# The tail between the last transformer layer and the experts, cut into five token groups that pass through all its stages one behind the other

## What was changed

x is loaded once into a buffer of its own (`XR`, in the memory that the layers' transposed activations held) while the last layer still runs, and VectorE adds it to X group by group inside that layer (`residual`). The weights of the GNN and the gate are loaded as soon as their memory is free. After the layer the five groups go through the tail one behind the other: VectorE does `gnn(g)` (bias, leaky relu, sum, statistics, Newton steps, normalizing) and then `route(g - 1)`; TensorE does `gn(g + 1)`, `zf_t(g)`, `positions(g - 1)`, `logits(g)`; GpSimd scatters a group's five tiles once it is routed. The gate's bias matmul and the exponential are done once for each group. Four of the five stores of x to the output now stand ahead of the first expert's weight loads. The last layer's statistics after its second half, which nothing read, are gone.

```diff
@@ -80,6 +80,7 @@
     QN_AT = range(NF - 3, NF)
+    RES_AT = range(8, 14, 2)
     RING = 4
@@ -216,8 +217,7 @@
         SKF = SKV[:, :, :, :].rearrange("p k a d -> p (k a d)")
-        xr = lambda b: b[0:P, 0:2 * TG * D].bitcast(f32).rearrange("p (j n) -> p j n", j=TG)
-        XR = (QS[:, :, :], xr(HHB[:, :]), xr(HLB[:, :]))
+        XR = ZB[0:P, 0:2 * T * D].bitcast(f32).rearrange("p (t n) -> p t n", t=T)
         lg = lambda n: SKF[0:P, n * T * EX:(n + 1) * T * EX].rearrange("p (t e) -> p t e", e=EX)
@@ -248,7 +248,7 @@
-        EFT = KVH[:, :, :, :].rearrange("p k a d -> p (k a d)").bitcast(f32)[:, 0:4 * P].rearrange("p (b n) -> p b n", b=2)
+        EFT = [b[:, :].bitcast(f32).rearrange("p (j n) -> p j n", j=TG) for b in (QTB, Z2B)]
         BSI = QTB[0:CT_, :].bitcast(i32)[:, 0:NCT * RW // 2].rearrange("p (j n) -> p j n", j=NCT)
@@ -272,6 +272,15 @@
         YE = SKV[0:CT_, :, :, :].rearrange("p a k d -> p (a k) d")
+        def gn_out(j):
+            return (PA[0], PA[0], PA[1], PA[1], PH[0])[j][0:P, j % 2 * D:j % 2 * D + D]
+        def lg_out(g):
+            return PC[g % 2][0:P, 0:TG * EX].rearrange("p (t e) -> p t e", e=EX)
+        def pos_out(g):
+            return PC[g % 2][0:P, 128:128 + TG * EX].rearrange("p (t e) -> p t e", e=EX)
@@ -479,16 +488,15 @@
             weights(L - 1, final=True)
-            sp.wait_ge(y_mm, L * T + 1)
+            sp.wait_ge(stage_free, L + 1)
             for n, (dst, src) in enumerate(((GNW, A["L0_gnn_W"].rearrange("(k p) n -> p k n", p=128)),
...
                 sp.dma_start(dst, src).then_inc(late_in, 16)
+            sp.wait_ge(q_mm, L * T)
             for g in range(G):
-                if g >= 3:
-                    sp.wait_ge(xt_done, (G - 3) * TG)
-                spread(sp, XR[g % 3], x_t[:, g * TG:(g + 1) * TG, :], P, xr_in)
+                spread(sp, XR[:, g * TG:(g + 1) * TG, :], x_t[:, g * TG:(g + 1) * TG, :], P, xr_in)
@@ -508,14 +516,18 @@
+            def store(g):
+                sp.wait_ge(xt_done, (g + 1) * TG)
+                spread(sp, o_t[:, g * TG:(g + 1) * TG, :], X[:, g * TG:(g + 1) * TG, :], P, out_done)
+            for g in range(G - 1):
+                store(g)
             sp.wait_ge(gn_mm, T)
...
             sp.dma_start(ERF.rearrange("p (e d) -> p e d", e=EX), A["ffn_rows"].rearrange("e r d -> r e d")).then_inc(eb_in, 16)
-            for g in range(G):
-                sp.wait_ge(xt_done, (g + 1) * TG)
-                spread(sp, o_t[:, g * TG:(g + 1) * TG, :], X[:, g * TG:(g + 1) * TG, :], P, out_done)
+            store(G - 1)
             sp.wait_ge(scattered, 16 * T)
@@ -626,18 +638,15 @@
-            pool.wait_ge(x2_done, L * T + 1)
-            for g in range(G):
-                pool.wait_ge(xr_in, 96 if g < 3 else 32 * G)
-                pool.tensor_tensor(XR[g % 3], XR[g % 3], X[:, g * TG:(g + 1) * TG, :], ALU.add).then_inc(xr_sum, 1)
+            pool.wait_ge(xr_sum, G)
             pool.iota(ROW[:, :, RW - 2:RW].bitcast(f32), [[P, T], [0, 1]], base=-N, channel_multiplier=1,
                       allow_small_or_imprecise_dtypes=True).then_inc(tok_done, 1)
             pool.wait_ge(tok_done, 1)
-            pool.wait_ge(route_done, 1)
-            pool.wait_ge(row_done, T + 1)
             pool.wait_ge(zero_in, 16 * ZD)
             for t in range(T):
+                if t % TG == 0:
+                    pool.wait_ge(route_done, t // TG + 1)
+                    pool.wait_ge(row_done, 2 * (t // TG + 1))
                 pool.indirect_dma_start(out=BUF, out_offset=bass.IndirectOffsetOnAxis(ap=SIX[:, t:t + 1], axis=0),
@@ -843,18 +852,22 @@
+            def gate_exp(g):
+                act.wait_ge(top_done, g + 1)
+                act.activation(L2[:, g * TG:(g + 1) * TG, :], L2[:, g * TG:(g + 1) * TG, :], ACT.Exp).then_inc(es_done, 1)
             for g in range(G):
+                if g >= 2:
+                    act.wait_ge(lg_mm, g - 1)
                 for j in range(TG):
                     t = g * TG + j
                     act.wait_ge(tf_mm, t + 1)
-                    if t >= 2:
-                        act.wait_ge(lg_mm, t - 1)
-                    act.activation(EFT[:, t % 2, :], PT[t % 2][:, 0:2 * P], ACT.Copy).then_inc(tf_done, 1)
+                    act.activation(EFT[g % 2][:, j, :], PT[t % 2][:, 0:2 * P], ACT.Copy).then_inc(tf_done, 1)
+                if g >= 1:
+                    gate_exp(g - 1)
                 act.activation(ROW[:, g * TG:(g + 1) * TG, 0:D], (ZN, ZN2)[g % 2][:, :, :], ACT.Copy).then_inc(row_hi, 1)
+            gate_exp(G - 1)
             act.sem_inc(er_done, 2)
-            act.wait_ge(top_done, 1)
-            act.activation(L2, L2, ACT.Exp).then_inc(es_done, 1)
@@ -930,7 +943,8 @@
             LN = NEWTON + 2
-            ONCE = LN + 1 + NEWTON + 1 + 2 * G + LN + 1 + 15
+            TAIL = G * (2 + LN + 16)
+            ONCE = LN + 1 + NEWTON + 1 + TAIL
@@ -1126,12 +1140,12 @@
-            def x2(g, it, j):
+            def x2(g, it, j, final):
                 dve.wait_ge(y_mm, it * TG + j + 2)
                 dve.scalar_tensor_tensor(tile(g, j), PA[(j + 1) % 2][0:P, 0:D], 1.0 / WS, tile(g, j),
                                          ALU.mult, ALU.add).then_inc(x2_done, 1)
-                if j >= 1:
+                if j >= 1 and not final:
                     dve.wait_ge(x2_done, it * TG + j + 1)
@@ -1147,10 +1161,18 @@
+            def residual(g):
+                dve.wait_ge(xr_in, 32 * G)
+                dve.wait_ge(x2_done, ((L - 1) * G + g + 1) * TG + 1)
+                dve.tensor_tensor(X[:, g * TG:(g + 1) * TG, :], X[:, g * TG:(g + 1) * TG, :], XR[:, g * TG:(g + 1) * TG, :],
+                                  ALU.add).then_inc(xr_sum, 1)
             def body(l, g, it, final, first=False, last=False, ahead=True):
                 if not first and not final:
                     z1_stats(g - 1, it - 1)
                 for u in range(2 * NF):
+                    if final and not ahead and u in RES_AT[:1 if last else G - 2]:
+                        residual(G - 2 if last else RES_AT.index(u))
                     if not first and not final and u in ZS_AT:
@@ -1175,7 +1197,7 @@
                 for j in range(TG):
-                    x2(g, it, j)
+                    x2(g, it, j, final)
                     if j == TG - 1 and not last:
@@ -1411,73 +1433,77 @@
-            cf = Chain(dve, d_head, 0, 2 * G + LN + 1 + 15, after=LN + NEWTON + 2)
+            cf = Chain(dve, d_head, 0, TAIL, after=LN + NEWTON + 2)
             dve.wait_ge(late_in, 64)
-            dve.wait_ge(x2_done, L * T + 1)
-            for g in range(G):
+            residual(G - 1)
+            def gnn(g):
                 V = (ZN, ZN2)[g % 2]
+                c = slice(g * TG, (g + 1) * TG)
+                if g >= 2:
+                    dve.wait_ge(row_done, 2 * (g - 1))
+                    dve.wait_ge(tf_mm, (g - 1) * TG)
+                dve.wait_ge(gn_mm, (g + 1) * TG)
                 for j in range(TG):
                     t = g * TG + j
-                    dve.wait_ge(gn_mm, t + 1)
-                    dve.scalar_tensor_tensor(V[:, j, :], PA[t % 2][0:P, 0:D], DO[:, t:t + 1], GNB, ALU.mult, ALU.add).then_inc(gn_read, 1)
+                    dve.scalar_tensor_tensor(V[:, j, :], gn_out(j), DO[:, t:t + 1], GNB, ALU.mult, ALU.add).then_inc(gn_read, 1)
                 dve.wait_ge(gn_read, (g + 1) * TG)
                 cf(dve.scalar_tensor_tensor(V[:, :, :], V[:, :, :], 0.2, V[:, :, :], ALU.mult, ALU.max))
-                dve.wait_ge(xr_sum, G if g >= 3 else g + 1)
-                cf(dve.tensor_tensor(X[:, g * TG:(g + 1) * TG, :], XR[g % 3], V[:, :, :], ALU.add))
+                cf(dve.tensor_tensor(X[:, c, :], X[:, c, :], V[:, :, :], ALU.add))
                 dve.sem_inc(xt_done, TG)
-                fill(g)
+                fill(0)
                 for t in range(g * TG, (g + 1) * TG):
                     ins = dve.bn_stats(ST0[:, t, :], X[:, t, :])
-            cf(ins)
-            fill(G)
-            for t in range(T):
-                ins = dve.bn_aggr(MV0[:, t, :], ST0[:, t, :])
-            cf(ins)
-            newton(cf, MV0[:, :, 1], EPS, DNT, DNI)
-            for g in range(G + 1):
-                if g >= 2:
-                    dve.wait_ge(row_done, (g - 1) * TG)
-                    dve.wait_ge(row_hi, g - 1)
-                    dve.wait_ge(tf_mm, (g - 1) * TG)
-                for j in range(TG * (g < G)):
+                cf(ins)
+                fill(1)
+                for t in range(g * TG, (g + 1) * TG):
+                    ins = dve.bn_aggr(MV0[:, t, :], ST0[:, t, :])
+                cf(ins)
+                newton(cf, MV0[:, c, 1], EPS, DNT[:, :, c], DNI[:, c])
+                for j in range(TG):
                     t = g * TG + j
-                    dve.tensor_scalar((ZN, ZN2)[g % 2][:, j, :], X[:, t, :], MV0[:, t, 0:1], DNT[:, 0, t:t + 1], ALU.subtract,
```

(147 more changed lines are left out.)

## What the kernel has to compute

```python
def reference(x, src, dst, ...):
    xn = _layernorm(x)                                      # (3125, 256)
    x = x + _L0_gnn_ref(xn, edges, W, b) + _L0_mix_ref(xn)  # mix: 4 transformer layers, linear attention
    return x + _L0_ffn_ref(_layernorm(x), ...)              # 8 experts, top 1, 256 -> 1024 -> 256

def _L0_gnn_ref(x, edge_index, W, b):
    h = x @ W                                               # self loops are added to the edges
    norm = dinv[src] * dinv[dst]
    out = segment_sum(norm[:, None] * h[src], dst) + b
    return leaky_relu(out, 0.2)

def _L0_ffn_ref(h, gate_w, gate_b, w1, b1, w2, b2):         # T = 3125, E = 8
    C = ceil(1.25 * T / E)
    probs = softmax(x @ gate_w + gate_b)
    idx = argmax(probs); prb = probs[idx]
    one_hot = jax.nn.one_hot(idx, E)
    pos = (cumsum(one_hot, axis=0) * one_hot).sum(-1) - 1   # place in the expert's buffer
    kept = pos < C
    buf[idx, pos] = x                                       # kept tokens only
    y = relu(buf @ w1 + b1) @ w2 + b2                       # per expert
    return y[idx, pos] * (prb * kept)
```

## Baseline

| | before |
|---|---|
| median of 3 runs | 1816.25 us (1809.27 to 1816.91) |
| the profiled execution, its own time | 1816.26 us |
| its span | 1814.5 us |
| PE busy / PE weight loads | 1478.3 us (81%) / 1197.3 us (66%) |
| DVE busy | 1243.7 us (69%) |
| ACT busy | 770.4 us (42%) |
| POOL busy | 685.8 us (38%) |
| mean granted TensorE clock | 0.913 |
| chain that ended last, by engine | PE 53%, DVE 18%, issue 9%, ACT 6%, POOL 2% |

### Profiler output for the unedited kernel

One profiled execution on the slowest core, in us unless ns is written; L12 is line 12 of the kernel. 1 busy time (PEld: TensorE's weight loads), 2 busy tenths in 40 slices (PEclk: granted clock), 3 DMA queues, 4 the chain that ended last, 5 costly groups with the idle time before them and its releaser, 6 DMA issues.

```text
span 1814.5 us, 36066 instructions
## 1 busy us (share of the span) xinstructions
PE 1478.3 (81%) x11875; PEld 1197.3 (66%) x11875; DVE 1243.7 (69%) x3713; ACT 770.4 (42%) x1702; POOL 685.8 (38%) x821
## 2 busy tenths in 40 slices
PE   4876789899787989989799899788999847249996
PEld 4654667788565878766677778457888737237774
DVE  7458778786567878757678785668777465426775
ACT  6554345553233434434144453324454302236663
POOL 2001434445200444440034445003555330447887
PEclk9999899999897999989799999889999975569998
DMA  5002412112110222221011112101222513154541
GB/s 127 1 24 81 146 47 57 54 55 64 54 49 4 59 57 58 59 82 48 2 45 56 53 56 71 38 1 38 63 61 68 87 29 119 36 153 138 150 110 27
DMA packets 70819, 114.62 MB, mean 63 GB/s; under 512 B 20290, under 2 KB 50822, under 8 KB 70648
## 3 DMA queue, kind: packets, MB, share of 16 engines
q0 software_dynamic: 33936, 68.55, 13.9%
q1 hardware_dynamic: 36712, 43.97, 8.3%
HBM read 97.25 MB, written 17.78 MB: 63 GB/s over the span
## 4 chain that ended last, share of the span: by engine, by line
PE 53%; DVE 18%; issue 9%; ACT 6%; POOL 2%; DVEq 1%; DMA 1%; SPq 0%; POOLq 0%; ACTq 0%
PE PA L1574 24%; PE PH L1574 15%; PE PC L1821 3%; ACT HFB L750 2%; DVE HLB L1527 2%; PE PC L1673 1%; POOL dispatched L641 1%; DVE ZN L951 1%; PE PT L1710 1%; PE PC L1803 1%; DVE HLB L1126 1%; PE PA L1953 1%; PE PT L1644 1%; ACT HHB L747 1%; PE PT L1731 1%
## 5 line engine op out<-in xcount | busy, mean ns | idle before, releaser
L611 POOL DMA_INDIRECT GB<-node_table,IB x400 | 392.1, 980 | 91.2 <-issue 73.3
L1574 PE MATMUL PH<-Z2B,W1H 128*128 128x250 f16 (+2 forms) x1536 | 348.0, 315 | 31.7 <-DVE Z2B L1117 17.9
L609 POOL TENSOR_TENSOR PPAD<-PPAD 128x1 f32<-128x1 f32 x200 | 48.0, 240 | 678.1 <-PE PC L1821 667.8
L1574 PE MATMUL PA<-W2H,HHB 128*125 128x256 f16 (+1 forms) x928 | 253.4, 273 | 1.0
L1574 PE MATMUL PA<-W2H,HLB 128*125 128x256 f16 (+1 forms) x928 | 252.9, 273 | 0.0
L1574 PE MATMUL PA<-W2L,HHB 128*125 128x256 f16 (+1 forms) x928 | 252.9, 273 | 0.0
L1574 PE MATMUL PH<-Z2B,W1L 128*128 128x375 f16 (+2 forms) x768 | 241.0, 314 | 0.0
L1574 PEld LDWEIGHTS PH<-Z2B,W1H 128*128 128x128 f16 x1536 | 141.5, 99 | 120.4 <-ACT HFB L750 33.2
L747 ACT ACTIVATE HHB<-PH,B1C 128x375 f16<-128x375 f32 (+1 forms) x320 | 168.0, 525 | 76.2 <-PE PH L1574 75.0
L736 ACT ACTIVATE Z2B<-PT 128x250 f16<-128x250 f32 x100 | 34.5, 379 | 375.9 <-PE PT L1731 375.6
L1126 DVE TENSOR_TENSOR HLB<-HFB,HHB 128x375 f16<-128x375 f32 (+1 forms) x320 | 151.6, 482 | 27.0 <-ACT HFB L750 26.5
(11 more groups left out here) (307 smaller groups left out, 3505.9 us busy)
## 6 DMA issues: line engine op xcount, KB each, us to landing
AB<-in_L_ffn_w SPq DMA_DIRECT2D x8, 1024.0 KB, 9.8
ZB<-in_L_ffn_w SPq DMA_DIRECT2D x8, 1024.0 KB, 8.7
GB<-node_table,IB POOLq DMA_INDIRECT x400, 2.8
SW<-in_L_mix_W SPq DMA_DIRECT2D x4, 1024.0 KB, 7.9
HHB<-in_L_mix_W SPq DMA_DIRECT2D x4, 1024.0 KB, 6.1
dispatched<-OH POOLq DMA_DIRECT2D x16, 249.9 KB, 5.9
QTB<-dispatched SPq DMA_DIRECT2D x8, 451.5 KB
X<-in_x SPq DMA_DIRECT2D x5, 560.0 KB
```

Of the source, the lines that this page charges most:

```text
L609: pool.tensor_tensor(PPAD[:, 2 + q:3 + q], PPAD[:, 0:1], PPAD[:, 1:2], ALU.add)
L611: pool.indirect_dma_start(out=GB[:, s, i, :], out_offset=None, in_=TAB, in_offset=bass.IndirectOffsetOnAxis(ap=IB[:, 2 * q + i:2 * q + i + ...
L1574: ins = pe.matmul(o, st(a, c), mv(b, c), start=(start and n == 0), stop=(stop and n == 3 * k - 1), **kw)
```

## Expected

A chain of stages, with no engine full, bounds the 176 us between last layer and first expert; interleaved, paced by VectorE, it takes 126. So 1816 - 50 + 3 = 1769 us, range 1755 to 1784.

## On the chip

Run time went down by 2.9%.

The changed kernel takes 1759.39 us (median of 4 runs, 1757.66 to 1767.67) against 1812.93 us (4 runs, 1809.27 to 1816.91) for the kernel before: ratio 0.9713, 95% interval 0.9673 to 0.9754, 53.5 us less. The profiled executions span 1755.7 and 1814.5 us, a difference of 58.8 us.

The account below looks back on a forecast made before the run.

Parts of the forecast that it names:

- Step 1: Start of the tail: fetching and adding x, 17.1 us, leaves the path; 5 us for the first GNN matmuls stay.
- Step 2: The five groups between last layer and experts: VectorE sets the pace, with TensorE's 38 us running beside its work.
- Step 3: GNN stage to end of routing: VectorE needs about 91 us, then the last group walks about 11 us without cover.
- the last group's walk: End of the groups: the last group's transposes, logits and positions run without cover, about 11 us.
- the waits at 18: GNN stage to routing: TensorE's position sums, about 1.5 us per group, 7 in all, and about 11 us uncovered at the end.
- The work of before: GNN stage to routing: VectorE's busy time for this work, taken from the kernel before, 65 us.
- Cutting the small operations into five: VectorE in the tail: four more rounds of some 30 instructions at about 0.16 us each, 19 us.
- Step 4: End of the tail: the last five scatters with landing, about 11 us, then 8 us for slots and transposes.
- Step 5: Last layer: 3.2 MB of x fetched beside the gathers, and VectorE waiting for them in mid-body, cost 3 us.
- The rival that was named: Last layer and tail: x stalls, delayed gathers, scatters and VectorE's chains doubling each other's length, near 1830 us; slower: 0.02.

## Looking back

### Why the prediction was right in direction and range, and 6.5 us too careful

**Outcome.** The forecast was 1769 us, from 1755 to 1784, with 0.96 for faster, and 47 us less than the kernel before. Measured: 1759.4 us, 53.5 us less. Of the 9.6 us between forecast and measurement 3 are the kernel before itself, which the forecast took at 1816 us and which had a median of 1812.9 beside the changed kernel.

**The main cause.** Between the last layer and the experts lay a chain of whole stages, each for all 25 tiles, 176.4 us long in the trace; cut into five groups that follow each other it takes 116.6 us. Three kernels split this into its parts. With x fetched and added in the last layer, and the stages left whole, the tail took 159.3 us (17.1 less). With the stages also interleaved by group but all scatters held until the last routing, it took 147.5 us (11.8 less again). With each group scattered as soon as it was routed, 116.6 us (30.9 less again). So half of the gain came from handing GpSimd its scatters by the group, which the interleaving makes possible: before, 25 scatters took 43.9 us from the first's start (1562.6) to the last's landing (1606.5) with the first expert's matmuls waiting for them, and now only the last five remain there. Putting TensorE's 38.0 us of transposes and logits under VectorE's work brought only 11.8 us. Why so little, an estimate from the traces: off the path went the 38.0 us, 13.6 us in which VectorE had waited for GNN products, and its 1.8 us wait for positions; onto it came 13.9 us of VectorE's work that had run beside the transposes, 24.0 us for small operations cut into five, and 3.9 us in which the last group waits for TensorE alone. That makes 11.6.

**Step 1: the fetch of x, put at 17.1 us, leaves the path.** The tail did get 17.1 us shorter with that part alone, but the agreement is luck. From the layer's last matmul to VectorE's first add of a GNN result to X the gain was 8.4 us (17.1 to 8.6), because the first group's GNN products and 3.9 us of VectorE's work, which the fetch had covered, remained. The forecast had put back 5 us for the products and nothing for VectorE. Nearly all the other 8.6 us came from VectorE no longer being slowed by GpSimd's adds of x (7.8 us), which the forecast did not have.

**Step 2: VectorE sets the pace of the groups.** Right. A group's turn took 17.1 us, VectorE being busy for 68.8 of 75.3 us from 1443.6 to 1518.9. With six chained five-column operations less in each group the tail fell by 6.5 us, five times 1.2 us and a wait of 0.53 us; with half of the GNN's matmuls left out it fell by 2.4 us, nearly all of it the first group's share.

**Step 3: from VectorE's first operation of the GNN stage to the end of the routing, put at 91 us for VectorE and 11 for the last group's walk.** This step failed, and it is where the forecast of the tail was too long: the stretch took 90.2 us (1443.6 to 1533.8) and not 102. VectorE's own work was put at 84 us and the waits at 18.
- The waits. An estimate of 1.5 us per group for TensorE's position sums, 7 in all, should have been near nothing: VectorE first does the 1.48 us row remainder and some small operations, and the sums are done by then, but for 0.52 us at the last group. The last group's walk was rightly sized on TensorE (11.4 us: 8.5 to the end of the logits, 2.9 for positions), but it was not without cover: VectorE routed the fourth group and made the row remainder meanwhile, and waited 3.39 us for the logits. With 0.53 us for ScalarE at the first routing all waits came to 4.4 us.
- The work of before, 65 us, had two errors. VectorE had been slowed in that trace: five leaky-relu operations had a mean of 2.017 us and five adds to X took 12.6 us in all, where each of the ten takes 1.49 us undisturbed, so 10.1 + 12.6 - 14.9 = 7.8 us went with GpSimd's adds. And 3.9 us of the first group's operations, which ran before the stage that was counted, were left out. That makes 61 us.
- Cutting the small operations into five, an estimate of 19 us, cost 24.0 of time. The Newton steps and the routing (without the row remainder) take 6.5 us in each group, 32.7 in all, and took 8.7 us once for all 25 tiles. VectorE's busy time rose by 18.4 us: 12.1 measured (82.15 to 94.23), plus the 7.8 of slowing that went, less 1.5 for the add of x that it now does there. The rest is gaps between chained operations. So the 84 us were nearly right (61 + 24) because three errors cancelled, and that is luck.

The lines of the kernel before on which the 7.8 us rest:

```profile
L1424 DVE SCALAR_TENSOR_TENSOR ZN<-ZN 125x1280 f32<-125x1280 f32 x5 | 10.1, 2017 | 0.2
L1426 DVE TENSOR_TENSOR X<-QS,ZN 125x1280 f32<-125x1280 f32 x2 | 5.6, 2789 | 2.9 <-POOL QS L632 2.8
L1426 DVE TENSOR_TENSOR X<-HLB,ZN 125x1280 f32<-125x1280 f32 x1 | 4.0, 4049 | 0.0
L1426 DVE TENSOR_TENSOR X<-HHB,ZN 125x1280 f32<-125x1280 f32 x2 | 3.0, 1492 | 0.1
```

**Step 4: the last group's scatters, 11 us, and 8 us from there to the expert.** Measured: 13.3 us from the end of the routing (1533.8) to the landing (1547.1), since three of the five scatters took 2.0 to 2.3 us beside VectorE's preparation of the first expert, and 7.2 us from there on. Right within 2.3 us.

**Step 5: 3 us lost in the last layer, to waiting for x.** The size was about right (4.1 us), the mechanism was not. VectorE waited 0.51 us for x. The time went because VectorE's 1.49 us adds stood in its queue ahead of the operation that empties a PSUM buffer of the transposed Q: TensorE was idle for 3.06 us, and then ran 2.8 us at a granted clock of 0.50, about 1 us more by an estimate. With the adds moved behind the layer and the fetch left in it, the layer took 230.7 us, no more than the 231.3 of before.

**The rival that was named,** in which scatters and VectorE's chained operations slow each other until the overlap is eaten, fell: VectorE's busy time in the tail was 94.2 us with the scatters beside it and 93.0 us with them held back. In each of the first four groups one scatter of five took 2.1 to 2.5 us and the others about 1.2.

### What to carry to other kernels

Before putting one engine's stage under another's, add up the engine that will then set the pace, at the durations that its operations have when nothing disturbs them, plus the time from start to start (0.20 us here) of every instruction that the cutting adds. Then ask of each wait for the other engine what already stands in the queue to cover it: of 18 us of waits that were put down here, 4.4 came. 38 us of TensorE under cover bought 11.8. Look for the stage in which one engine issues a row of slow DMAs and the next stage waits for all of them; once the stages were interleaved, handing it work by the group was worth more than all the rest (30.9 of 59.8 us). When work is moved into a stage that looks half idle, ask what in the engine's queue it will stand in front of: four adds on a VectorE that was 70% busy cost the layer 4 us, because TensorE waited for an operation behind two of them.

### What the runs showed of the hardware

- **VectorE and GpSimd.** Two elementwise operations of 125x1280 in fp32, each with two inputs in SBUF, did not run side by side in this trace: they took turns. In the kernel before (timeline):

```profile
1450.13 1.49 DVE L1424 SCALAR_TENSOR_TENSOR ZN<-ZN 125x1280 f32<-125x1280 f32 x1
1454.46 4.08 DVE L1426 TENSOR_TENSOR X<-QS,ZN 125x1280 f32<-125x1280 f32 x1 [2.84 <-POOL QS L632]
1450.65 3.71 POOL L632 TENSOR_TENSOR QS<-QS,X 125x1280 f32<-125x1280 f32 x1 [23.00 <-DMA HLB<-in_x]
1454.33 2.87 POOL L632 TENSOR_TENSOR HHB<-HHB,X 125x1280 f32<-125x1280 f32 x1
1457.16 4.13 POOL L632 TENSOR_TENSOR HLB<-HLB,X 125x1280 f32<-125x1280 f32 x1
```

  The one that began second waited for the other. VectorE's operation at 1450.13 us took its usual 1.49 us, and GpSimd's add of 1450.65 ended 2.74 us after it. GpSimd's add of 1454.33 then took 2.87 us, and VectorE's add, begun just behind it, took 4.08 us and ended 1.34 us after it. GpSimd's next add ended 2.75 us after VectorE's. No run has such an add of GpSimd alone. An indirect DMA of GpSimd that began during such an operation of VectorE was the longer one too: VectorE's 1.49 us operations at 1474.75 and 1476.28 us kept their length, and the scatter issued at 1475.16 us took 2.15 us where most take 1.19, ending 1.07 us after the first of the two. The Trainium skill, page GPSIMD Engine Reference, section Specifications, says that GpSimd shares its SBUF interfaces with VectorE and that contention comes with VectorE instructions in a two-port mode or with two SBUF inputs. By that rule, the traces agree: both VectorE operations in the way of the long scatter have two SBUF inputs.
- **Small VectorE operations.** One of 25 columns took 184 ns in the kernel before, one of 5 columns 160 to 170 ns, and started every 0.20 us in a chain; a fifth of the data saved a tenth of the time. The Trainium skill, page VectorE: DVE Perf Modes, section on the TRN2 errata, says that operations with a source in SBUF pay a fixed extra cost per instruction, so that many small tiles pay it many times; the 18.4 us of VectorE's busy time that the cutting into five cost here are in line with it.
- **TensorE's granted clock** was 0.50, the level of 1.2 GHz, through all 38.0 us of transposes and logits before, behind a 4.8 us stretch in which TensorE was idle. Interleaved, its mean over the groups was 0.70. While VectorE set the pace, the time did not hang on it: with half of the GNN's matmuls left out the mean over the tail was 0.56 for 0.66, and the tail was still 2.4 us shorter. In the last group's uncovered stretch (1524.2 to 1533.8 us), where VectorE waited for TensorE, the clock was 0.50 again; no run shows what full speed would have saved there.
